# Moving four dense groups behind the last step, with a reordered softmax chain and three classes of late rows

## The chip, the cores and the metric

One core of a Trainium2 chip runs the whole program. The metric is device time in microseconds (us), the median of 3 runs. TensorE is called PE, VectorE DVE, ScalarE ACT, GpSimd POOL and SyncE SP.

## What is computed

The reference applies two graph layers to x (100000 x 128, f32), with 25000 edges sorted by destination, each under a residual and a layer norm:

```python
x = _layernorm(x + _L0_gnn_ref(x, edge_index, ...), axis=-1)   # messages, segment_sum, update
x = _layernorm(x + _L1_gnn_ref(x, edge_index, ...), axis=-1)   # 4 heads, softmax over the edges of a node
```

In the second layer each edge (and one loop per node) gets alpha = leaky_relu(a_src[src] + a_dst[dst]); a softmax over the edges of a destination gives e, and `out = segment_sum(h[src] * (e + 1), dst)`. Most of the 100000 nodes are the destination of no edge: for those the layers fold into one dense product per row and one norm. Only rows that are a destination need the graph part.

## The kernel before

**Dense groups.** x is cut into 196 groups of 512 rows (128 partitions x 4 rows). For a group, SP loads x (`load_x`, L482), PE transposes it into PSUM (`transpose_x`, L872), DVE or ACT copies that to SBUF (`keep_xt`, L1456; `keep_xt_d`, L1227), PE multiplies by a 256-column weight in two halves (`make_yz`, L888 and the bias L890), ACT takes squares and a root (`dense_stats`, L1134 and L1149), DVE forms the reciprocal and scales into `out_st` (`finish_dense`, L1472 and L1477; or `scale_of` on DVE, L1830, and `scale_rows` on ACT, L1246), and SP stores the group (`store_out`). Groups go through everything in the order of their numbers, and two PSUM banks (or four, in stages C, S and post) hold their products.

**Stages.** The edges lie as 128 partitions x 196, taken 4 columns at a step, 49 steps (`NV`) for a pass. Stage A (source rows), B (destination rows, first layer's end; one ACT instruction L1163 a step), C (46 steps: search for the source rows, two dense groups a step, and the gathers of POOL, L772), a softmax stretch S, and D (49 steps: weighted sums, totals on PE L1093, L1097, L1099, norms, one dense group a step in the first 48). Dense groups are dealt to stages by constants: 17 in A, `B_N = 19` in B, 2 in the gap, 92 in C, `S_N = 4` in S (`between`), 48 in D, and the rest, 14, behind D (`post`). The order on each engine is the order in which the code is written.

**Softmax chain.** DVE keeps alphas step by step in C (`alpha_add`, `alpha_leaky`, `alpha_max`), scans a running maximum per head in column ranges (`running_max` L1747, `first_max` L1754 and L1756), and behind step 45 handles the last 12 columns (L1839 to L1845), makes `f_max` (L1848), and trades edges between partitions through PE (L1070, L1071, L1074, L1075; counters `soft_dve`, `soft_pe`). ACT takes two exponentials (L1258, L1260) between two table loads (L1254, L1261). DVE then scans sums, trades them through PE (L1081, L1082), adds and inverts them for the first chunk of columns (`add_sums` L1899, `invert_sums` L1907) and brings weights to PSUM (L1943), which starts D. Later chunks (from steps 8, 24 and 40, `W_STARTS`) are prepared inside D's steps by `prepare_weights`: four heads of `add_sums` in each of two steps, two heads of `invert_sums` in each of the next two.

**Writing the destination rows.** The dense result of a destination row is overwritten by POOL's indirect scatter (L807, 4 a step), so a row may only be scattered when the dense group that covers it is stored. Rows are sorted by destination, so partitions below `early` go in D's own steps; the rest of the partitions are late rows: SP copies them to DRAM (`store_late`, L644), loads them packed (`load_late`, L678), and POOL scatters them at the end (L821). `wait_for_dense` (L788 to L791) reads from a table how many group stores a partition needs and waits for them. `LEVELS` gives, from a step on, `early` and the cut between the two late classes; the first class (2688 rows, 21 scatters) waits for the groups of partition 123, the second (896 rows, 7) for all. The very first row of each partition is written last (L826).

## Time and profile before

| | |
|---|---|
| median of 3 runs | 1214.19 us (1212.85 to 1214.42) |
| the profiled execution | 1213.39 us, its span 1211.7 us |
| PE busy | 1064.9 us, 88% |
| DVE, ACT, POOL busy | 79%, 67%, 66% |
| last dense group finished (L1477) | 1181.54 us |
| last scatter (L826) | 1200.67 us |

The span is the traced part of the execution; 1.7 us lie around it. Busy shares are means over stages with different limits, so the text goes stage by stage. A row of a timeline gives the start and length of one instruction (or of several merged, with their count), and in brackets how long its engine was idle before it and what it waited for. Matmuls overlap, so PE's rows run over each other's ends.

### The profile page before, as it was taken

The numbers are of one execution on the slowest core, as the hardware profiler recorded it, in microseconds if no ns is written. First come the engines' busy times: TensorE is split into PE (matmuls) and PEld (weight loads), VectorE is DVE, ScalarE is ACT, GpSimd is POOL, SyncE is SP. The second block draws the span as 40 slices with busy tenths as digits, with TensorE's granted clock in tenths as the row PEclk, the third lists the DMA queues.
The fourth block names the chain that finished last, engine by engine and source line by source line (L and its number), as shares of the span: only waits on it lengthen the run. The fifth ranks groups of instructions, "written<-read, shape, count | busy, mean of one in ns | idle before, by whom it ended". The sixth has DMA issues, their size and how long they took to land.

```text
span 1211.7 us, 24819 instructions
## 1 busy us (share of the span) xinstructions
PE 1064.9 (88%) x6613; PEld 847.5 (70%) x6666; DVE 961.8 (79%) x3670; ACT 809.3 (67%) x3384; POOL 794.3 (66%) x840
## 2 busy tenths in 40 slices
PE   2899999998989999997899999998699999999790
PEld 1898888887888888886677777776455555555460
DVE  6577778777888888886988888887789888888751
ACT  0455555554767776765788888887767777777770
POOL 6677777775667666641777777772147766677755
PEclk9999999999999999999999999998899999999985
DMA  2366665654777777766677778776489989989651
GB/s 81 92 182 172 171 167 159 178 161 122 237 228 234 229 240 230 229 207 205 195 221 232 231 226 234 227 211 218 136 267 279 289 260 283 281 269 279 206 200 37
DMA packets 191476, 251.56 MB, mean 208 GB/s; under 512 B 28931, under 2 KB 99568, under 8 KB 191337
## 3 DMA queue, kind: packets, MB, share of 16 engines
q1 hardware_dynamic: 165225, 210.88, 55.6%
q0 software_dynamic: 26112, 39.09, 13.2%
q8 instruction: 55, 0.90, 0.3%
q14 instruction: 84, 0.69, 0.2%
HBM read 144.63 MB, written 118.24 MB: 217 GB/s over the span
## 4 chain that ended last, share of the span: by engine, by line
PE 33%; DVE 29%; ACT 21%; issue 12%; DMA 2%; POOL 1%; SPq 0%; DVEq 0%; ACTq 0%; POOLq 0%
PE bank L888 11%; ACT squares L1134 10%; ACT squares_e L1134 4%; PE bank L872 4%; DVE out_st L1477 3%; PE bank L913 3%; DVE rows L1964 3%; DVE x_t L1456 3%; ACT rows L1284 3%; DVE delta L1617 3%; DVE rows L1954 3%; ACT root_z L1149 2%; PE bank L919 2%; PE bank L929 2%; DVE y_e L1624 2%
## 5 line engine op out<-in xcount | busy, mean ns | idle before, releaser
L888 PE MATMUL bank<-w_yz,x_t 128*128 128x256 f32 x1568 | 403.8, 387 | 8.3 <-DVE x_t L1456 5.5
L1134 ACT ACTIVATE squares<-bank 128x256 bf16<-128x256 f32 (+1 forms) x784 | 290.0, 376 | 75.6 <-PE bank L890 75.3
L888 PEld LDWEIGHTS bank<-w_yz,x_t 128*128 128x128 f32 x1568 | 271.6, 193 | 59.4 <-DVE x_t L1456 9.6
L772 POOL DMA_INDIRECT rows<-h_rows,q_i x196 | 197.6, 1008 | 95.4 <-issue 89.3
L807 POOL DMA_INDIRECT out<-rows,dst_inner x196 | 188.7, 963 | 103.6 <-issue 57.4
L729 POOL DMA_INDIRECT ring<-in_x,heads_all x196 | 186.9, 954 | 88.0 <-issue 49.0
L729 POOL DMA_INDIRECT ring<-in_x,src_i x196 | 185.6, 947 | 69.1 <-issue 65.1
L1477 DVE TENSOR_TENSOR out_st<-bank,s_z 128x256 f32<-128x256 f32 x384 | 162.9, 424 | 13.8 <-DVE s_z L1472 0.7
L1134 ACT ACTIVATION_READ_ACCUMULATOR squares<-bank 128x1 f32 (+1 forms) x784 | 157.6, 201 | 0.0
L872 PEld LDWEIGHTS bank<-ident,x_in 128*128 128x128 f32 (+1 forms) x784 | 91.2, 142 | 76.4 <-issue 66.8
L872 PE MATMUL bank<-ident,x_in 128*128 128x128 f32 (+1 forms) x784 | 120.8, 277 | 27.1 <-DVE x_t L1456 18.2
L1472 DVE RECIPROCAL s_z<-root_z 128x2 f32<-128x2 f32 x384 | 62.2, 162 | 89.5 <-ACT root_z L1149 84.2
L1149 ACT ACTIVATE root_z<-q_z,eps_col 128x2 f32<-128x2 f32 x392 | 115.9, 296 | 13.3 <-DVE s_z L1472 0.5
L890 PE MATMUL bank<-bias_z,ones_b 128*128 128x258 bf16 x392 | 108.9, 278 | 0.0
L1134 ACT ACTIVATE squares_e<-bank 128x128 bf16<-128x128 f32 x196 | 51.4, 277 | 81.6 <-PE bank L920 79.6
L1284 ACT ACTIVATE rows<-bank,shift,rstd 128x128 f32<-128x128 f32 x196 | 73.7, 461 | 23.1 <-DVE shift L2008 23.1
L997 PE MATMUL bank<-w_y,e_t 128*128 128x128 f32 x392 | 76.6, 277 | 2.7 <-DVE delta L1504 1.2
L998 PE MATMUL bank<-w_m,e_t 128*128 128x128 f32 x392 | 76.5, 277 | 0.0
L1456 DVE COPY x_t<-bank 128x512 f32<-128x512 f32 x98 | 66.6, 679 | 12.1 <-PE bank L872 12.0
L1545 DVE SCALAR_TENSOR_TENSOR bank<-bank,src_half,count_t 128x196 f32<-128x196 f32 x196 | 74.6, 421 | 0.0
L1490 DVE SCALAR_TENSOR_TENSOR rows<-rows,same,bank 128x128 f32<-128x128 f32 x195 | 67.6, 347 | 8.4 <-PE bank L913 3.0
L1186 ACT COPY x_t<-bank 128x512 f32<-128x512 f32 x49 | 28.7, 585 | 62.4 <-PE bank L896 62.4
(335 smaller groups left out, 2190.4 us busy)
## 6 DMA issues: line engine op xcount, KB each, us to landing
x_in<-in_x SPq DMA_DIRECT2D x195, 256.0 KB
out<-out_st SPq DMA_DIRECT2D x195, 256.0 KB
src_rows<-delta SPq DMA_DIRECT2D x49, 264.0 KB
rows<-src_rows SPq DMA_DIRECT2D x49, 264.0 KB
h_rows<-delta SPq DMA_DIRECT2D x49, 264.0 KB
node_rows<-node SPq DMA_DIRECT2D x49, 256.0 KB
ring<-node_rows SPq DMA_DIRECT2D x49, 256.0 KB, 3.6
sum_rows<-rows SPq DMA_DIRECT2D x49, 256.0 KB
```

Of the source, the lines that this page charges most:

```text
L729: pool.indirect_dma_start(dest, None, table, bass.IndirectOffsetOnAxis(ap=idx[:, t:t + 1], axis=0)).then_inc(landed, 16)
L772: pool.indirect_dma_start(rows[:, t, :], None, h_rows.rearrange("p (t c) -> (p t) c", c=HA), bass.IndirectOffsetOnAxis(ap=q_i[:, t:t + 1], ...
L807: pool.indirect_dma_start(out[:, :], bass.IndirectOffsetOnAxis(ap=dst_inner[0:early, t:t + 1], axis=0), rows[0:early, t, 0:D], None, bound ...
L872: mm = pe.transpose(bank[:, XT_BANK, j * P:j * P + parts], x_in[0:parts, k, j * D:(j + 1) * D], ident[0:parts, 0:parts])
L888: pe.matmul(bank[0:parts, b, j * 256:j * 256 + 256], x_t[:, k % 2, r:r + parts], w_yz[:, :], start=j == 0, stop=True, skip_group_check=True)
L890: pe.matmul(bank[0:parts, b, :].rearrange("p (j c) -> p j c", j=2)[:, :, D - 1:2 * D], ones_b[:, 0:parts], bias_z[:, :].rearrange("p (j c) ...
L997: pe.matmul(bank[:, 6, c], e_t[:, s % 2, c], w_y[:, :], start=False, stop=True, skip_group_check=True)
L1134: return nc.scalar.activation(squares_to, in_, ACT.Square, scale=float(D) ** -0.5, accum_out=out1)
L1149: nc.scalar.activation(root_z[0:parts, half, :], q_z[0:parts, half, :], ACT.Sqrt, bias=eps_col[0:parts, 1:2]).then_inc(root_done, 1)
L1284: last = nc.scalar.activation(rows[:, v * ST + j, 0:D], bank[:, 4 + v % 4, j * D:(j + 1) * D], ACT.Identity, bias=shift[:, v % 2, j:j + 1] ...
L1456: v_.tensor_copy(dst4, src4).then_inc(xt_ready, 1)
L1477: v_.tensor_tensor(o2, z2, s2, ALU.mult).then_inc(out_ready, 1)
```

## The change

Three dense groups leave stage B (19 to 16) and one leaves S (4 to 3); the four come behind D (14 to 18). The alphas of all 49 steps are done inside C's steps, the running maximum of columns 128 to 167 in step 43 and of the last 28 in step 45, ahead of a dense group's finish. PE, ACT and DVE take the softmax chain's steps ahead of dense work that was in front of them. The chunks' sums and inverses in D are spread over seven steps in halves. Behind D, DVE copies a group's transposed x before it finishes the group two in front. Late rows fall into three classes of 2432, 512 and 896 rows (19, 4 and 7 scatters); the first waits for the groups of partition 120, the second for those of partition 123, the third for all. SP stores three pieces of late rows a step where it stored two. POOL gets a drain ahead of its first wait for dense groups.

```diff
-LEVELS = ((0, 104, 123), (3, 105, 123), (19, 112, 123), (28, 112, 124), (46, 120, 124))
-LATE_N = (2688, 896)
+LEVELS = ((0, 100, 120, 123), (7, 105, 120, 123), (9, 105, 121, 123), (19, 110, 121, 123), (23, 112, 121, 123), (28, 112, 121, 124))
+LATE_N = (2432, 512, 896)
...
-    A_N, B_N, G_N, S_N = 17, 19, 2, 4
+    A_N, B_N, G_N, S_N = 17, 16, 2, 3
...
-            a, b = [max(0, w - 4 + max(0, w - 42)) for w in (v, v + 1)]
+            a, b = [max(0, w - 4 + max(0, w - 39)) for w in (v, v + 1)]
...
-            return node[:, c, :] if k == 1 else ring[:, c, :] if c < 4 else e_t[:, c - 4, :]
+            return node[:, c, :] if k == 2 else e_t[:, 1, :] if k == 1 else ring[:, c, :] if c < 4 else e_t[:, 0, :]
...
+            pool.drain()
...
-            pool.wait_ge(late_idx_loaded, 16 * 2)
-            for k in range(2):
-                if k == 0:
-                    wait_for_dense(len(LEVELS), LEVELS[-1][2])
+            pool.wait_ge(late_idx_loaded, 16 * 3)
+            for k in KINDS:
+                if k < 2:
+                    wait_for_dense(len(LEVELS) + k, LEVELS[-1][2 + k])
                 else:
                     for m in range(4):
                         pool.wait_ge(out_stored[m], 16 * (NG // 4))
...
             transpose_x(between[0])
-            make_yz(LAST_C)
-            transpose_x(between[1])
             pe.wait_ge(soft_dve, SOFT_EDGES)
             pe.transpose(bank[0:H, 4, 0:P], f_max[:, :], ident[:, :])
             pe.transpose(bank[0:H, 4, P:2 * P], node_a[:, H:2 * H, T - 1], ident[:, :]).then_inc(soft_pe, 1)
-            make_yz(between[0], (0,))
+            make_yz(LAST_C, (0,))
             pe.wait_ge(soft_dve, SOFT_TURNED)
             pe.transpose(bank[:, 5, 0:H], going_up[0:H, 0:P], ident[0:H, 0:H])
             pe.transpose(bank[:, 5, H:2 * H], going_down[0:H, 1:P + 1], ident[0:H, 0:H]).then_inc(soft_pe, 1)
-            make_yz(between[0], (1,))
+            make_yz(LAST_C, (1,))
+            transpose_x(between[1])
+            make_yz(between[0])
             transpose_x(between[2])
             make_yz(between[1])
-            transpose_x(between[3])
             pe.wait_ge(soft_dve, SOFT_SUMS)
             pe.matmul(bank[:, 5, 2 * H:3 * H], carry_from[:, :], hD[:, :, T - 1], start=True, stop=True)
             pe.matmul(bank[:, 5, 3 * H:4 * H], back_from[:, :], hA[:, :, 0], start=True, stop=True).then_inc(soft_pe, 1)
             make_yz(between[2])
-            make_yz(between[3])
...
             transpose_x(post[0])
-            for g in post[1:]:
-                transpose_x(g)
-                make_yz(prior(g))
-            make_yz(post[-1])
+            transpose_x(post[1])
+            for g, ahead_of_it in zip(post, post[2:] + [None, None]):
+                make_yz(g)
+                if ahead_of_it is not None:
+                    transpose_x(ahead_of_it)
...
             keep_xt_d(between[1])
-            dense_stats(between[0])
-            scale_rows(between[0])
             nc.scalar.activation(eps_col[:, 2:3], eps_col[:, 0:1], ACT.Exp)
 
 
@@ -1259,10 +1259,11 @@
             act.wait_ge(soft_dve, SOFT_EXP2)
             nc.scalar.activation(hC[:, :, :], hC[:, :, :], ACT.Exp).then_inc(soft_act, 1)
             nc.scalar.activation(eps_col[:, 3:4], eps_col[:, 0:1], ACT.Sqrt, bias=eps_col[:, 1:2])
+            dense_stats(between[0])
+            scale_rows(between[0])
             keep_xt_d(between[2])
             dense_stats(between[1])
             scale_rows(between[1])
-            keep_xt_d(between[3])
             dense_stats(between[2])
             scale_rows(between[2])
...
-                    if v == 0:
-                        dense_stats(between[3])
-                        scale_rows(between[3])
...
+                if v == C_STEPS - 1:
+                    running_max(168, T)
+                    first_max(2, 168, T)
+                    soft(v_.tensor_reduce(f_max[:, :], f_part[:, :, :].rearrange("p k h -> p h k"), AX.X, ALU.max), wait=False)
+                    assert chain["soft"] == SOFT_EDGES
                 finish_dense(prior(gs[1]))
...
-                if v == C_STEPS - 1:
-                    running_max(128, C_STEPS * ST)
-                    first_max(1, 128, C_STEPS * ST)
+                if v == 43:
+                    running_max(128, 168)
+                    first_max(1, 128, 168)
...
-            rest_t = bass.ds(C_STEPS * ST, T - C_STEPS * ST)
...
-            running_max(C_STEPS * ST, T)
-            first_max(2, C_STEPS * ST, T)
-            soft(v_.tensor_reduce(f_max[:, :], f_part[:, :, :].rearrange("p k h -> p h k"), AX.X, ALU.max), wait=False)
-            assert chain["soft"] == SOFT_EDGES
-            finish_dense(LAST_C)
...
-            scale_of(between[0])
...
+            finish_dense(LAST_C)
...
-            scale_of(between[1])
+            scale_of(between[0])
...
-                    if v == v0 - 6:
-                        add_sums(c, in_first, 0)
-                    if v == v0 - 5:
-                        add_sums(c, in_tail, H)
-                    if v == v0 - 4:
-                        invert_sums(c, slice(0, 2))
-                    if v == v0 - 3:
-                        invert_sums(c, slice(2, H))
+                    if v0 - 8 <= v < v0 - 6:
+                        add_sums(c, in_first, 0, range(2 * (v - v0 + 8), 2 * (v - v0 + 9)))
+                    if v0 - 6 <= v < v0 - 4:
+                        add_sums(c, in_tail, H, range(2 * (v - v0 + 6), 2 * (v - v0 + 7)))
+                    if v0 - 5 <= v < v0 - 1:
+                        invert_sums(c, slice(v - v0 + 5, v - v0 + 6))
...
             invert_sums(0, slice(0, H))
+            scale_of(between[1])
...
-                keep_xt(g)
-                finish_dense(prior(g))
-            finish_dense(post[-1])
+            keep_xt(post[1])
+            for g, ahead_of_it in zip(post, post[2:] + [None, None]):
+                if ahead_of_it is not None:
+                    keep_xt(ahead_of_it)
+                finish_dense(g)
...
```

In `step_a`, `store_late` and `load_late` of SP the loops over `range(2)` become loops over three classes.

Where instructions move: first DVE at the end of step 45 and behind it, before (the first two rows are the second half of a dense group's finish; L1747 to L1756 is the running maximum, L1839 to L1845 the alphas of the last 12 columns):

```order
L1472 RECIPROCAL s_z<-root_z 128x2
L1477 TENSOR_TENSOR out_st<-bank,s_z 128x256
L1747 SCALAR_TENSOR_TENSOR heads_all<-heads_all 128x56 x4
L1754 TENSOR_TENSOR x_t<-heads_all 128x224
L1756 TENSOR_REDUCE f_part<-x_t 128x4
L1839 TENSOR_TENSOR heads_all<-rows,heads_all 128x4x12
L1842 SCALAR_TENSOR_TENSOR heads_all<-heads_all 128x4x12
L1845 TENSOR_TENSOR heads_all<-heads_all 128x4x12
L1747 SCALAR_TENSOR_TENSOR heads_all<-heads_all 128x12 x4
L1754 TENSOR_TENSOR x_t<-heads_all 128x48
L1756 TENSOR_REDUCE f_part<-x_t 128x4
L1848 TENSOR_REDUCE f_max<-f_part 128x4
```

and now (the first four rows are alphas, L1470 and L1475 the finish, L1745 to L1754 the running maximum):

```order
L1771 TENSOR_TENSOR heads_all<-heads_all 128x4x4
L1759 TENSOR_TENSOR heads_all<-rows,heads_all 128x4x4
L1765 SCALAR_TENSOR_TENSOR heads_all<-heads_all 128x4x4
L1771 TENSOR_TENSOR heads_all<-heads_all 128x4x4
L1745 SCALAR_TENSOR_TENSOR heads_all<-heads_all 128x28 x4
L1752 TENSOR_TENSOR x_t<-heads_all 128x112
L1754 TENSOR_REDUCE f_part<-x_t 128x4
L1808 TENSOR_REDUCE f_max<-f_part 128x4
L1470 RECIPROCAL s_z<-root_z 128x2
L1475 TENSOR_TENSOR out_st<-bank,s_z 128x256
L1470 RECIPROCAL s_z<-root_z 128x2
L1475 TENSOR_TENSOR out_st<-bank,s_z 128x256
```

`f_max` stood behind the finish of a group and now stands ahead of it, and its running maximum has 28 columns where there were 56 and 12.

ACT at the exponentials, before (L1134, L1149 and L1246 are the statistics and the scaling of a group in S; L1227 copies transposed x):

```order
L1227 COPY x_t<-bank 128x512
L1134 ACTIVATE squares,q_z<-bank 128x256 x2
L1149 ACTIVATE root_z<-q_z,eps_col 128x2
L1134 ACTIVATE squares,q_z<-bank 128x256 x2
L1149 ACTIVATE root_z<-q_z,eps_col 128x2
L1246 ACTIVATE out_st<-bank,s_z 128x128 x4
L1254 ACT_TABLE_LOAD
L1254 ACTIVATE eps_col<-eps_col 128x1
L1258 ACTIVATE heads_all<-heads_all 128x784
L1260 ACTIVATE heads_all<-heads_all 128x784
L1261 ACT_TABLE_LOAD
L1261 ACTIVATE eps_col<-eps_col 128x1
```

and now:

```order
L1229 COPY x_t<-bank 128x512
L1254 ACT_TABLE_LOAD
L1254 ACTIVATE eps_col<-eps_col 128x1
L1258 ACTIVATE heads_all<-heads_all 128x784
L1260 ACTIVATE heads_all<-heads_all 128x784
L1261 ACT_TABLE_LOAD
L1261 ACTIVATE eps_col<-eps_col 128x1
L1136 ACTIVATE squares,q_z<-bank 128x256 x2
L1151 ACTIVATE root_z<-q_z,eps_col 128x2
L1136 ACTIVATE squares,q_z<-bank 128x256 x2
L1151 ACTIVATE root_z<-q_z,eps_col 128x2
L1248 ACTIVATE out_st<-bank,s_z 128x128 x4
```

The group that stood between the copy and the exponentials' table load now stands behind the second table load.

POOL behind D, before (L821 are the late scatters; TENSOR_LOAD to TENSOR_TENSOR is one `wait_for_dense`):

```order
L807 DMA out<-rows,dst_inner 100000x128 x8
L801 DMA y_e<-sum_rows,first_at 128x128
L807 DMA out<-rows,dst_inner 100000x128 x4
L788 TENSOR_LOAD groups_due
L788 ISA x2
L791 TENSOR_TENSOR due_f<-ident 128x1
L821 DMA out<-ring,late_i 100000x128 x16
L821 DMA out<-e_t,late_i 100000x128 x5
L821 DMA out<-node,late_i 100000x128 x7
L826 DMA out<-x_t,first_write 100000x128
```

and now (L824):

```order
L810 DMA out<-rows,dst_inner 100000x128 x4
L791 TENSOR_LOAD groups_due
L791 ISA x2
L794 TENSOR_TENSOR due_f<-ident 128x1
L824 DMA out<-ring,late_i 100000x128 x16
L824 DMA out<-e_t,late_i 100000x128 x3
L791 TENSOR_LOAD groups_due
L791 ISA x2
L794 TENSOR_TENSOR due_f<-ident 128x1
L824 DMA out<-e_t,late_i 100000x128 x4
L824 DMA out<-node,late_i 100000x128 x7
L829 DMA out<-x_t,first_write 100000x128
```

The first late class has 19 scatters and its own wait, and a second wait stands ahead of the next 4.

## Rows read from the trace of the kernel before

**Rows 1.** Windows: softmax gap, D; stretch, length, PE, PEld, DVE, ACT, POOL, clock, DMA.

```profile
837.00:863.00 26.00, 17.36 (x68) 12.87 (x67) 21.37 (x63) 17.27 (x58) 0.19 (x1) 0.74 0.44 142
877.00:1131.00 254.00, 244.74 (x920) 136.03 (x918) 224.68 (x831) 193.40 (x712) 169.76 (x180) 1.00 0.89 272
```

**Rows 2.** Timeline, ACT, stage B, L1163 once a step; start, length, instruction, [idle before].

```profile
348.28 0.30 ACT L1163 ACTIVATE root_e<-ms_e,eps_col 128x4 f32<-128x4 f32 x1
...
359.76 0.30 ACT L1163 ACTIVATE root_e<-ms_e,eps_col 128x4 f32<-128x4 f32 x1
...
375.95 0.30 ACT L1163 ACTIVATE root_e<-ms_e,eps_col 128x4 f32<-128x4 f32 x1
```

**Rows 3.** Timeline, DVE, end of C to the first weights.

```profile
836.45 1.00 DVE L1747 TENSOR_TENSOR_SCAN heads_all<-heads_all 128x56 f32<-128x56 f32 x4
...
840.26 0.17 DVE L1848 TENSOR_REDUCE f_max<-f_part 128x4 f32<-128x12 f32 x1
...
843.34 0.22 DVE L1858 TENSOR_SCALAR carry<-bank,gate 128x4 f32<-128x4 f32 x1 [1.22 <-PE bank L1075]
...
846.85 0.18 DVE L1830 RECIPROCAL s_z<-root_z 128x4 f32<-128x4 f32 x1 [1.01 <-ACT root_z L1149]
...
850.63 1.94 DVE L1879 TENSOR_TENSOR_SCAN heads_all<-same,heads_all 128x196 f32<-128x196 f32 x4 [0.40 <-ACT heads_all L1258]
...
859.53 0.50 DVE L1943 TENSOR_TENSOR bank<-heads_all 128x128 f32<-128x128 f32 x2
```

**Rows 4.** Timeline, PE, the softmax gap and the second product of D.

```profile
840.48 0.37 PE L1070 MATMUL bank<-ident,f_max 128*4 128x128 f32 x1 [2.59 <-DVE f_max L1848]
...
875.07 1.10 PE L888 MATMUL bank<-w_yz,x_t 128*128 128x256 f32 x4 [2.56 <-DVE out_st L1477]
```

**Rows 5.** Timeline, ACT, first steps of D.

```profile
867.55 0.36 ACT L1134 ACTIVATE squares<-bank 128x256 bf16<-128x256 f32 x1
...
870.12 1.14 ACT L1246 ACTIVATE out_st<-bank,s_z 128x128 f32<-128x128 f32 x4 [0.37 <-DVE s_z L1830]
```

**Rows 6.** Timeline, PE L1097, one a step of D: six steps to a chunk, two quiet ones.

```profile
965.35 1.02 PE L1097 MATMUL bank<-delta,ident 128*128 128x512 f32 x2
...
1000.75 1.12 PE L1097 MATMUL bank<-delta,ident 128*128 128x512 f32 x2 [0.59 <-DVE delta L1972]
...
1022.18 1.07 PE L1097 MATMUL bank<-delta,ident 128*128 128x512 f32 x2
...
1032.89 1.07 PE L1097 MATMUL bank<-delta,ident 128*128 128x512 f32 x2
```

**Rows 7.** Timeline, PE and DVE, behind the last step.

```profile
1151.73 1.11 PE L872 MATMUL bank<-ident,x_in 128*128 128x128 f32 x4 [3.38 <-DMA x_in<-in_x]
1152.64 1.91 PE L888 MATMUL bank<-w_yz,x_t 128*128 128x256 f32 x4
...
1158.47 0.68 DVE L1456 COPY x_t<-bank 128x512 f32<-128x512 f32 x1
...
1162.22 0.63 PE L872 MATMUL bank<-ident,x_in 128*128 128x128 f32 x4 [0.29 <-DVE x_t L1456]
...
1164.64 0.60 PE L872 MATMUL bank<-ident,x_in 128*128 128x128 f32 x4
...
1166.66 0.68 DVE L1456 COPY x_t<-bank 128x512 f32<-128x512 f32 x1
...
1167.48 0.63 PE L872 MATMUL bank<-ident,x_in 128*128 128x128 f32 x4 [0.29 <-DVE x_t L1456]
```

**Rows 8.** Chain of waits, the last dense store: start, length, what.

```profile
1181.98 1.88 DMA out<-out_st
```

**Rows 9.** Timeline, POOL, behind the main scatter.

```profile
1163.73 0.19 POOL L791 TENSOR_TENSOR due_f<-ident 128x1 f32<-128x1 f32 x1 [10.00 <-DMA out<-out_st]
1164.42 1.03 POOL L821 DMA_INDIRECT out<-ring,late_i  x1 [0.50 <-issue]
...
1200.67 0.99 POOL L826 DMA_INDIRECT out<-x_t,first_write  x1 [0.30 <-issue]
```

More of the change, by code:

```diff
@@ L73, in build @@
     POST_N = NG - D0 - D_DENSE
-    assert D_DENSE < NV and POST_N == 14
+    assert D_DENSE < NV and POST_N == 18
     assert D == P and T == NV * ST and N == FULL * GROUP + TAIL * J and NG == 4 * NV
@@ L80, in build @@
     LT = [n // LP for n in LATE_N]
-    late_parts, at = [], [0, LATE_N[0]]
-    for (v0, early, last), v1 in zip(LEVELS, [level[0] for level in LEVELS[1:]] + [NV]):
-        late_parts.append((v0, v1, (early, last, P), tuple(at)))
-        at = [at[k] + (late_parts[-1][2][k + 1] - late_parts[-1][2][k]) * (v1 - v0) * ST for k in range(2)]
-    assert at == [LATE_N[0], sum(LATE_N)] and all(n == t * LP for n, t in zip(LATE_N, LT)) and LT[0] <= 6 * ST and LT[1] <= 2 * ST
+    KINDS = range(3)
+    late_parts, at = [], [sum(LATE_N[:k]) for k in KINDS]
+    for (v0, *cuts), v1 in zip(LEVELS, [level[0] for level in LEVELS[1:]] + [NV]):
+        late_parts.append((v0, v1, (*cuts, P), tuple(at)))
+        at = [at[k] + (late_parts[-1][2][k + 1] - late_parts[-1][2][k]) * (v1 - v0) * ST for k in KINDS]
+    assert at == [sum(LATE_N[:k + 1]) for k in KINDS] and all(n == t * LP for n, t in zip(LATE_N, LT))
+    assert LT[0] <= 5 * ST and LT[1] <= ST and LT[2] <= 2 * ST
     EDGES_LAST = E - (P - 1) * T
@@ L545, in _ @@
             store_hs(NV - 1)
-            sp.wait_ge(late_idx_saved, 16 * 2 * len(late_parts))
-            for k in range(2):
-                sp.dma_start(late_i[0:LP, k * LT[0]:k * LT[0] + LT[k]], late_region(late_idx, k)).then_inc(late_idx_loaded, 16)
+            sp.wait_ge(late_idx_saved, 16 * 3 * len(late_parts))
+            for k in KINDS:
+                sp.dma_start(late_i[0:LP, sum(LT[:k]):sum(LT[:k + 1])], late_region(late_idx, k)).then_inc(late_idx_loaded, 16)
             def store_node(v, i, s):
@@ L642, in store_late @@
                 part = late_part(v)
-                for k in range(2):
+                for k in KINDS:
                     sp.dma_start(step_cols(late_of(late_rows, part, k), v - part[0]).rearrange("q (t d) -> q t d", d=D),
@@ L673, in load_late @@
                 sp.wait_ge(parts_made, NV)
-                sp.wait_ge(late_saved, 16 * 2 * NV)
-                for k in range(2):
+                sp.wait_ge(late_saved, 16 * 3 * NV)
+                for k in KINDS:
                     for c in range(-(-LT[k] // ST)):
@@ L809, in _ @@
                                             ).then_inc(out_scattered, 16)
-            pool.wait_ge(late_idx_loaded, 16 * 2)
-            for k in range(2):
-                if k == 0:
-                    wait_for_dense(len(LEVELS), LEVELS[-1][2])
+            pool.wait_ge(late_idx_loaded, 16 * 3)
+            for k in KINDS:
+                if k < 2:
+                    wait_for_dense(len(LEVELS) + k, LEVELS[-1][2 + k])
                 else:
@@ L820, in _ @@
                 for i in range(LT[k]):
-                    pool.indirect_dma_start(out[:, :], bass.IndirectOffsetOnAxis(ap=late_i[0:LP, k * LT[0] + i:k * LT[0] + i + 1],
+                    pool.indirect_dma_start(out[:, :], bass.IndirectOffsetOnAxis(ap=late_i[0:LP, sum(LT[:k]) + i:sum(LT[:k]) + i + 1],
                                                                                  axis=0),
@@ L1091, in total_x1 @@
                 if v in (2, 3):
-                    pe.wait_ge(out_ready, 2 * between[-1][0] + v - 1)
+                    pe.wait_ge(out_ready, 2 * between[1][0] + v - 1)
                 pe.matmul(bank[:, 4 + s, :], ident[:, :], ring[:, s, :], start=True, stop=False)
@@ L1891, in _, with add_sums @@
             assert chain["soft"] == SOFT_W
-            def add_sums(c, mask, first_head):
+            def add_sums(c, mask, first_head, heads_now=range(H)):
                 a, b = w_chunk(c)
                 dve.wait_ge(soft_dve, chain["soft"])
-                for h in range(H):
+                for h in heads_now:
                     k = first_head + h
@@ L2018, in step_d @@
                     self_part(v, s)
-                    if v < 2:
-                        scale_of(between[2 + v])
+                    if v == 0:
+                        scale_of(between[2])
                     edge_sum(v, 2)
```

20 lines of the change are left out of this document (5 added, 15 removed).

## The prediction

> **What bounds the kernel now.** Read the windows by stage first, then inside each stretch the timeline of the engine that waits. In D, PE is busy 244.7 of 254.0 us with the full clock granted, while DVE has 224.7 [rows 1]: PE sets D's pace, and dense groups cost their PE time there. Stage B has steps with and without a dense group, so what a group costs is read off its steps. In the softmax gap PE is busy 17.4 of 26.0 us at a mean granted clock of 0.74 [rows 1]: DVE's chain sets the end, and PE's wait for `f_max` is 2.59 us [rows 4]. Behind D, two limits alternate: PE, which feeds the 14 groups, and POOL, which waits 10.00 us for a dense store and then scatters without a break from 1164.42 to its last start at 1200.67 [rows 9]. That last stretch is 28 scatters at 1.295 us. The last store leaves at 1181.98 and takes 1.88 us [rows 8], long before the 7 scatters that need it come up. So before, the dense groups behind D had slack, and POOL's late start set the end.
>
> I count against the profiled execution, 1213.39 us with a span of 1211.7. The median of the runs shown is 0.80 above it.
>
> **Stage B, three groups fewer.** From 348.28 to 359.76 are two steps with one group, 11.48 us, and from there to 375.95 three steps with one group, 16.19 us [rows 2]. So a plain step takes 4.71 and a group adds 2.06. With 19 groups in 49 steps these two patterns alternate, 27.67 for five steps; with 16 every third step has one, 16.19 for three. Over 48 steps that is 265.6 against 259.0: **-6.6 us**. Bounds: three groups at the 2.06 they add, -6.2, and three at their PE time of 2.42 (below), -7.3.
>
> **Softmax chain, up to the first weights.** Before, from the first running maximum at 836.45 to the weights at 859.53 are 23.1 us [rows 3].
> - The maximum of 56 columns with its two `first_max` steps (1.00 us and what follows, to 838.3) goes into step 43, where DVE has room. The last 12 columns and their alphas, up to `f_max` at 840.26, become one scan of 28 columns. Between the scans of 12 and 56 columns I put it and its reductions at 1.4 us. Together -2.4.
> - DVE waits 1.22 us for PE's turn [rows 3], since half a product stands ahead of it on PE. `f_max` now comes ahead of a group's finish, so PE runs that half while DVE finishes the group: about 0.4 of the wait stays, -0.8.
> - The wait of 1.01 for `between[0]`'s root [rows 3] leaves the chain, as its statistics go behind the exponentials on ACT: -1.0. DVE's wait of 0.40 for the first exponential is filled with the finish of LAST_C: -0.4. The second group's reciprocal and its wait now stand ahead of the weights: +0.5.
>
> Sum **-4.1**. Bounds: the first item alone, -2.4, and -6 if PE keeps its clock through the gap (each half product saves half of 1.91 us, [rows 7]). What is late next is still DVE. In C the extra work hides in DVE's waits for ACT; without that cover it would be 1.8 us (836.45 to 838.3).
>
> **Start of D.** The fourth group of S kept ACT from 867.55 to the end of its scaling (870.12 + 1.14), 3.7 us with the wait for DVE in it [rows 5], ahead of the first step's normalised rows and the statistics of D's first group. PE then waited 2.56 us at 875.07 [rows 4]. Without it ACT is ready 3.7 us sooner. DVE is late next: half of the next chunk's sums, two heads a step, come into these first steps. I take **-2.8**. Bounds: 0, if DVE's norms set that point anyway, and -3.7.
>
> **Weight chunks in D.** Two quiet steps take 10.71 us, the six steps into a 64-column chunk 35.40, which is 3.27 above three quiet pairs [rows 6]. There are two such chunks and one of 36 columns. The work stays the same; spread over seven steps it meets DVE's slack (12% of D, [rows 1]) more often. About 1 us a chunk comes back, less at the short one: **-2.5**. Bounds: 0, and -8 if all of it hides.
>
> **Behind D.** The same SP queue loads the sixth group's x late: PE waits 3.38 us for it and goes on at half clock, 1.91 us for half a product and 1.11 for a group's transposes that take 0.63 later, at 1162.22 [rows 7]. A clean group takes 2.42 (1162.22 to 1164.64), but every second one waits 0.29 for DVE's copy, so two take 5.26 (to 1167.48) [rows 7]. The new DVE order copies a group's x ahead of finishing the one two in front, so I take 2.42 for all. From 1151.73 the ten groups left took 30.2 us to the store: 4.8 for the first at half clock, nine at 2.63 and 1.7 of statistics and finish. Fourteen take 4.8 + 13 x 2.42 + 1.7 = 38.0. Four more late stores of SP ahead of that load, mostly hidden in waits, add 0.6. The last store then leaves 8.4 later in this frame, at 1190.4, lands at 1192.3, and seven scatters at 1.295 put the last one at 1201.4, against 1200.67: **+0.8**. POOL is no bound: its first class needs only groups stored in D, so it starts at about 1154 without the 10.00 us wait, and 23 scatters end near 1184, ahead of that store. Bounds: +3.5 if the pace stays at 2.63, and -5 if the wait for x goes. Moving POOL's work earlier is worth 10 us there, and the four groups eat it.
>
> **The copies beside POOL.** POOL now scatters while DVE copies in all of this stretch. A copy takes 0.68 us with POOL idle (1158.47) and 0.68 with POOL scattering (1166.66) [rows 7], so I add nothing. The Trainium skill, SBUF — State Buffer, section "Who interferes with whom", says that a copy of VectorE can enter a mode that takes ports shared with GpSimd, and whichever comes second is blocked; here the trace does not show it. By that rule it is the third rival.
>
> The third late store is one more SP issue a step; PE has no wait for a load in D's rows, so it costs nothing, and 0.4 us a step if that cover were gone. The drain stands where POOL waits for D to start: nothing.
>
> **Sum:** -6.6 - 4.1 - 2.8 - 2.5 + 0.8 = -15.2, so 1198.2 for an execution like the profiled one and **1199.0** as a median.
>
> **Rivals.**
> - *The groups come back whole.* D's start is set by DVE, the chunks cost the same, and the pace behind D stays 2.63: -6.6 - 4.1 + 3.5 = -7.2, 1207.0. For it: DVE has 88% of D, and its total work is the same. Against it: the 2.56 us wait ends with a group whose statistics stood behind the removed one.
> - *The late load goes.* If the sixth group's x lands in time, PE keeps its clock behind D: -15.2 - 5 = -20, 1194.0. Against it: the queue order on SP is the same.
> - *Copies and scatters block each other.* Thirteen copies behind D each waiting out a scatter of 1.03 us [rows 9] add 13.4: -1.8, 1212.4, within what can be told. The two copies above speak against it.
> - *Slower: PE stays at half clock behind D.* PE's wait for the sixth group's x gets longer, as its work ahead of it is done sooner. It fell to 1.2 GHz there for two groups before. A group at half clock costs 2.4 us more; more than six further groups at it (15.2 / 2.4) turn the gain around, and ten make it +8.8, 1223.0. Against it: PE is nearly without pause behind the wait, and the rows show it back at full speed by 1162 [rows 7]. The Trainium skill's page TensorE: Matmul & The Clock Gate, section "What's actually happening", calls the throttled state the default, which activity releases.
>
> **How the numbers follow.** Forecast 0.60, groups whole 0.22, late load gone 0.10, copies 0.03, half clock 0.05. A measurement of this kernel tells about 0.2%, 2.4 us. Faster is the first three, 0.92; the copies are the same, 0.03; slower 0.05. For the range: the shallow ends of the terms, which take in the first rival, give 1208, and the second rival with a little more from the chunks gives 1192.5. The last two rivals and deeper sums stay outside.
>
> **What would show it.** In the new profile: L1163's successor every 5.40 us on the mean; `f_max` followed within 18.9 us by the first weights (19.3 before); no wait above 2 us at D's second product; six steps ahead of a chunk under 34.5 us; POOL's first late scatter right behind the main ones, then a pause of about 8 us before the last eight; groups behind D 2.42 us apart. I am wrong if the pause is missing (then POOL still sets the end), if the stretch behind D is longer by over 12 us, or if B's steps do not shorten.

## The result, and the profile after

| | before | after |
|---|---|---|
| median | 1213.59 us (1212.85 to 1214.42, 4 runs) | 1202.97 us (1202.65 to 1203.19, 4 runs) |
| ratio | | 0.9912 (95% interval 0.9895 to 0.9929) |
| profiled execution, its span | 1213.39, 1211.7 | 1203.04, 1201.3 |

The kernel is 10.6 us faster, where the prediction's sum took off 15.2, to 1199.0 (range 1192.5 to 1208.0). The two traces, cut at the same instructions, give the span's 10.4 us stage by stage:

| stretch | before | after | change | predicted |
|---|---|---|---|---|
| start to B's first ACT root | 291.82 | 293.22 | +1.4 | 0 |
| B, first to last root | 266.43 | 259.91 | -6.5 | -6.6 |
| B's last root to `f_max`, to the first weights | 282.01 + 19.27 | 277.67 + 18.08 | -5.5 | -4.1 |
| first weights to D's third step | 18.42 | 16.57 | -1.9 | -2.8 |
| D's third step to its last | 253.53 | 252.19 | -1.3 | -2.5 |
| D's last step to the start of the last scatter | 69.19 | 71.31 | +2.1 | +0.8 |
| last scatter to the end of the span | 11.03 | 12.35 | +1.3 | 0 |

The 1.4 us in the first row is mostly scatter between executions: the same code reached B's first root at 291.6 to 292.7 in the profiled runs of the variants below. The third row scatters too: in the eight other profiles with the same code up to there, B's last root to `f_max` is 277.6 to 279.1, so the -5.5 may be up to 1.4 too large.

Stage B, in the timeline of ACT (the successor of [rows 2], three steps apart, one group among them):

```profile
342.62 0.30 ACT L1165 ACTIVATE root_e<-ms_e,eps_col 128x4 f32<-128x4 f32 x1
...
358.83 0.30 ACT L1165 ACTIVATE root_e<-ms_e,eps_col 128x4 f32<-128x4 f32 x1
```

16.21 us, against 16.19 in [rows 2]: a step costs what it did, and the pattern with one group in three steps now holds all through B.

The softmax chain, in the timeline of DVE (against [rows 3]):

```profile
829.38 0.78 DVE L1745 TENSOR_TENSOR_SCAN heads_all<-heads_all 128x28 f32<-128x28 f32 x4
...
830.80 0.17 DVE L1808 TENSOR_REDUCE f_max<-f_part 128x4 f32<-128x12 f32 x1
830.88 0.16 DVE L1470 RECIPROCAL s_z<-root_z 128x2 f32<-128x2 f32 x1
...
833.03 0.22 DVE L1845 TENSOR_SCALAR carry<-bank,gate 128x4 f32<-128x4 f32 x1 [0.38 <-PE bank L1076]
...
838.81 0.16 DVE L1470 RECIPROCAL s_z<-root_z 128x2 f32<-128x2 f32 x1
...
845.96 0.17 DVE L1877 COPY carry<-bank 128x8 f32<-128x8 f32 x1 [1.11 <-PE bank L1084]
```

From the last scan to `f_max` are 1.42 us where 3.81 stood (836.45 to 840.26). Behind `f_max` (830.88) now comes the finish of a group that stood ahead of the scans before, 1.2 us more off the way to `f_max`. It is still on DVE's way to the weights: the finish that stood behind `f_max` before now follows at 838.81, and takes 1.07 us there where a wait of 0.40 was [rows 3]. The wait for PE's turn fell from 1.22 to 0.38. In its place before, DVE's finish behind `f_max` and PE's half product ahead of the turn:

```profile
840.35 0.16 DVE L1472 RECIPROCAL s_z<-root_z 128x2 f32<-128x2 f32 x1
...
840.86 1.91 PE L888 MATMUL bank<-w_yz,x_t 128*128 128x256 f32 x4
```

and the half product now:

```profile
831.24 1.03 PE L891 MATMUL bank<-w_yz,x_t 128*128 128x256 f32 x4
```

The clock granted for it was 0.50 before and 1.00 now, behind an idle time of 2.59 and of 1.50 us. It takes 0.88 us less, and the wait lost 0.84. Of eleven profiles with this order and 1.50 us of idle time, nine ran the half product at the full clock, and two, of experiments 5 and 8, at 1.2 GHz for all or most of it. There the wait is back, in experiment 5:

```profile
830.27 1.91 PE L891 MATMUL bank<-w_yz,x_t 128*128 128x256 f32 x4
...
832.74 0.22 DVE L1845 TENSOR_SCALAR carry<-bank,gate 128x4 f32<-128x4 f32 x1 [1.15 <-PE bank L1076]
```

So this fall goes with PE's clock and not with the order.

Behind D, PE's timeline (against [rows 7]):

```profile
1139.24 1.11 PE L875 MATMUL bank<-ident,x_in 128*128 128x128 f32 x4 [6.60 <-DMA x_in<-in_x]
...
1140.14 1.91 PE L891 MATMUL bank<-w_yz,x_t 128*128 128x256 f32 x4
...
1146.75 0.60 PE L875 MATMUL bank<-ident,x_in 128*128 128x128 f32 x4
...
1149.13 0.60 PE L875 MATMUL bank<-ident,x_in 128*128 128x128 f32 x4
```

Groups now follow each other in 2.38 us (1146.75 to 1149.13), but the wait for x has grown from 3.38 to 6.60. SP's DMA issues ahead of that load, and the load itself in the chain of waits:

```profile
1127.05 0.36 SPq L484 DMA_DIRECT2D x_in<-in_x  x1
1128.31 1.77 SPq L680 DMA_DIRECT2D ring<-late_rows  x4
1130.13 0.91 SPq L680 DMA_DIRECT2D e_t<-late_rows  x2
1131.08 1.19 SPq L680 DMA_DIRECT2D node<-late_rows  x2
1132.31 0.44 SPq L495 DMA_DIRECT2D out<-out_st  x1
1132.80 0.46 SPq L484 DMA_DIRECT2D x_in<-in_x  x1
```

```profile
1132.80 6.39 DMA x_in<-in_x
...
1177.37 1.78 DMA out<-out_st
```

The x load is issued at 1132.80, when PE has just run out of work (1139.24 less 6.60 is 1132.64), behind eight loads of late rows, and lands 6.39 us later. The last dense store leaves at 1177.37 and takes 1.78. POOL's timeline (against [rows 9]):

```profile
1139.07 0.22 POOL L794 TENSOR_TENSOR due_f<-ident 128x1 f32<-128x1 f32 x1
1139.44 1.02 POOL L824 DMA_INDIRECT out<-ring,late_i  x1 [0.16 <-issue]
...
1180.02 0.97 POOL L824 DMA_INDIRECT out<-node,late_i  x1 [11.20 <-DMA out<-out_st]
...
1188.95 0.97 POOL L829 DMA_INDIRECT out<-x_t,first_write  x1 [0.30 <-issue]
```

The wait of 10.00 us ahead of the first late scatter is gone. In its place POOL waits 11.20 us ahead of the last class, for the last dense store: the dense groups set the end now.

### The profile page after: what moved, and what is told of

Read it like the earlier page. It is cut to its first block, busy times and chain, and to the rows that moved or that the text cites. A ratio compares the mean times of both kernels' runs of the same rounds, so it can differ in the third digit from the quotient of the medians.

```text
span 1201.3 us, 24948 instructions
## 1 busy us (share of the span) xinstructions
PE 1065.0 (89%) x6666; PEld 845.6 (70%) x6666; DVE 961.7 (80%) x3686; ACT 809.2 (67%) x3379; POOL 797.6 (66%) x843
## 4 chain that ended last, share of the span: by engine, by line
PE 31%; DVE 31%; ACT 19%; issue 12%; POOL 3%; DMA 2%; SPq 1%; DVEq 0%; POOLq 0%; ACTq 0%
PE bank L891 11%; ACT squares L1136 9%; PE bank L875 4%; ACT squares_e L1136 4%; DVE rows L1950 3%; DVE delta L1615 3%; DVE out_st L1475 3%; ACT rows L1285 3%; DVE rows L1940 3%; DVE x_t L1454 2%; ACT root_z L1151 2%; POOL ring L731 2%; DVE y_e L1622 2%; DVE s_z L1470 2%; PE bank L922 2%
## 5 line engine op out<-in xcount | busy, mean ns | idle before, releaser
L1475 DVE TENSOR_TENSOR out_st<-bank,s_z 128x256 f32<-128x256 f32 (+1 forms) x386 | 163.9, 425 | 13.4
L1470 DVE RECIPROCAL s_z<-root_z 128x2 f32<-128x2 f32 (+1 forms) x386 | 62.2, 161 | 70.4 <-ACT root_z L1151 62.3
L1454 DVE COPY x_t<-bank 128x512 f32<-128x512 f32 (+1 forms) x99 | 67.4, 681 | 27.9 <-PE bank L875 27.9
```

The lines of the kernel that those rows point to most:

```text
L1454: v_.tensor_copy(dst4, src4).then_inc(xt_ready, 1)
L1470: v_.reciprocal(s_z[0:parts, half, :], root_z[0:parts, half, :]).then_inc(s_made, 1)
L1475: v_.tensor_tensor(o2, z2, s2, ALU.mult).then_inc(out_ready, 1)
```

## The experiments

Each is the changed kernel with one edit, unless it says otherwise. Ratios are to the kernel before, measured on the same chip (its medians there are 1212.7 to 1214.1); the changed kernel stands at 0.9912.

**1. x ahead of the late rows.** SP's order behind D:

```diff
-            load_x(ahead(post[0]))
-            for v in range(NV - 4, NV):
-                store_late(v)
-            load_x(ahead(post[1]))
-            load_late()
-            store_out(post[0])
+            for g, v in zip(post, range(NV - 4, NV - 1)):
+                load_x(ahead(g))
+                store_late(v)
+            store_out(post[0])
+            store_late(NV - 1)
+            load_x(ahead(post[3]))
+            store_out(post[1])
+            late = load_late()
...
                     load_x(ahead(g))
+                next(late, None)
```

> From the changed kernel, SP behind D: x of the next four groups goes between the last stores of late rows, and the eight loads of late rows go two at a time behind x loads instead of all at once ahead of the seventh group's x. Theory (PE's wait of 6.60 us at 1139.24 is SP's queue: the x load is issued late and lands behind 1.9 MB of late rows): the wait and the half clock after it (about 2.3 us) go, the last dense store leaves some 9 us earlier, the end with it: about 1194, and POOL, with 31 scatters of 1.285 us from 1139.4, is just short of being the bound. Rival (the transfers share one bandwidth, so the wait only moves to another group): a wait of 3 to 6 us for x in a later group, 1200 to 1203.

1196.08 us, 0.986 (0.9842 to 0.9878). PE's rows behind D show no wait for x but this:

```profile
1142.54 0.66 PE L881 MATMUL bank<-ident,x_in 128*128 128x128 f32 x4 [0.59 <-DMA x_in<-in_x]
```

and the last group finishes at 1168.12 instead of 1176.92. The x that PE waited for, the sixth group's, is now issued at 1123.81, and a later x load still takes as long to land as before:

```profile
1123.81 0.36 SPq L484 DMA_DIRECT2D x_in<-in_x  x1
```

```profile
1135.68 6.81 DMA x_in<-in_x
```

The theory holds: 8.8 us lay in SP's order, and the rival's wait of 3 to 6 us in a later group did not come. What the order changes is when x is issued, 9 us sooner, and not how long a load takes behind late rows. The end moved by 6.9 only, as POOL now waits for its own late rows and is the bound:

```profile
1143.22 1.01 POOL L830 DMA_INDIRECT out<-ring,late_i  x1 [4.17 <-DMA e_t<-late_rows]
```

**2. Three groups back to B.** `B_N = 19`, 15 behind D:

```diff
-A_N, B_N, G_N, S_N = 17, 16, 2, 3
+A_N, B_N, G_N, S_N = 17, 19, 2, 3
```

> From the changed kernel: three dense groups back from behind D to stage B (B_N 19, 15 behind D), all else kept. Theory (the dense stores behind D set the end now, so a group costs there what it saved in B): B grows by 6.5 us, behind D three groups at 2.39 us fall away, 7.2: 1202 to 1203, no difference from the changed kernel. Rival (fewer groups in B is what gave the gain, POOL sets the end behind D): 6.5 us slower than the changed kernel, about 1209.5.

1203.43 us, 0.9915 (0.9898 to 0.9931): no difference. B is 265.96 long, 6.05 more than with 16, and the last group finishes 51.33 behind D's last step instead of 59.28. PE's wait for x and POOL's for the last store:

```profile
1147.73 1.11 PE L875 MATMUL bank<-ident,x_in 128*128 128x128 f32 x4 [6.67 <-DMA x_in<-in_x]
```

```profile
1180.49 0.97 POOL L824 DMA_INDIRECT out<-node,late_i  x1 [3.24 <-DMA out<-out_st]
```

Behind D the three groups cost 7.95 us (2.65 each), more than B saves; the rest of the difference lies between, where C is 2.8 and D's start 2.0 us longer in this profile and D 1.2 shorter. So moving three groups from B behind D gave nothing by itself.

**3. POOL's first class waits as before.**

```diff
-wait_for_dense(len(LEVELS) + k, LEVELS[-1][2 + k])
+wait_for_dense(len(LEVELS) + k, LEVELS[-1][3])
```

> From the changed kernel: the first class of late rows waits for the groups of the same partition as the second, as the first of two classes did before. Theory (POOL's early start is what pays for the groups behind D): POOL waits from 1139 until the group that covers partition 123 is stored, some seven groups ahead of the last, about 1162.5; then 30 scatters of 1.285 us to 1201: 1214 to 1216, slower than before. Rival (POOL had room behind D in any case): 1203 to 1205.

1215.25 us, 1.0021 (1.0011 to 1.0030): slower than before. The first late scatter and the last one:

```profile
1161.03 1.01 POOL L824 DMA_INDIRECT out<-ring,late_i  x1 [0.49 <-issue]
...
1200.64 0.97 POOL L829 DMA_INDIRECT out<-x_t,first_write  x1 [0.30 <-issue]
```

POOL's late start set the end before; unless the first class waits for fewer groups, the change gains nothing at all.

**4. The order behind D as before**, on PE and DVE:

```diff
+            for g in post[1:]:
+                transpose_x(g)
+                make_yz(prior(g))
...
+            for g in post[1:]:
+                keep_xt(g)
+                finish_dense(prior(g))
```

> From the changed kernel: PE's and DVE's order behind D as before (a group's copy behind the finish of the group in front). Theory (every second copy comes 0.29 us or more late, 2.63 us a group instead of 2.39; the groups ahead of the wait for x hide theirs in it): 12 groups at 0.24 us, about 3 us slower than the changed kernel, 1206. Rival (the order makes no difference, the pace is PE's own): 1203.

1205.33 us, 0.9930 (0.9913 to 0.9947), 2.4 us slower by the medians, though the two intervals overlap. The pairs of [rows 7] are back:

```profile
1147.08 0.63 PE L875 MATMUL bank<-ident,x_in 128*128 128x128 f32 x4 [0.21 <-DVE x_t L1453]
1149.56 0.63 PE L875 MATMUL bank<-ident,x_in 128*128 128x128 f32 x4
1152.35 0.63 PE L875 MATMUL bank<-ident,x_in 128*128 128x128 f32 x4 [0.21 <-DVE x_t L1453]
```

5.27 us for two groups, 2.64 each. PE's wait for x is 4.73 here instead of 6.60, so the last group finishes 61.03 us behind D's last step against 59.28.

**5. Weight chunks as before.** `prepare_weights` with its four steps:

```diff
-                    if v0 - 8 <= v < v0 - 6:
-                        add_sums(c, in_first, 0, range(2 * (v - v0 + 8), 2 * (v - v0 + 9)))
+                    if v == v0 - 6:
+                        add_sums(c, in_first, 0)
...
```

> From the changed kernel: the sums and inverses of D's later weight chunks as before, four heads and two heads at a time in four steps. Theory by the prediction (spreading them over seven steps was worth 2.5 us): D is 2.5 us longer, 1205.5. Theory by the two traces (D from its third step to its end is 253.5 before and 252.2 after): 1.3 us longer at most, 1203 to 1204.3. Rival (DVE has no more room in seven steps than in four): D as long as in the changed kernel, 1203.

1203.73 us, 0.9922 (0.9909 to 0.9936): not to be told from the changed kernel. The trace tells more: D from its third step is 253.44 long, 1.25 more. Six steps to the second chunk, there and in the changed kernel:

```profile
951.79 1.02 PE L1098 MATMUL bank<-delta,ident 128*128 128x512 f32 x2
...
987.22 1.12 PE L1098 MATMUL bank<-delta,ident 128*128 128x512 f32 x2 [0.63 <-DVE delta L1960]
```

```profile
952.52 1.13 PE L1098 MATMUL bank<-delta,ident 128*128 128x512 f32 x2
...
987.21 1.13 PE L1098 MATMUL bank<-delta,ident 128*128 128x512 f32 x2 [0.63 <-DVE delta L1958]
```

35.43 and 34.69. The work starts two steps sooner now, so the steps ahead of these six are longer: over ten steps to 997.94 it is 56.84 and 56.52. A third of a microsecond a chunk is saved there, not one.

**6. Late alphas as before.** The alphas of the last three steps and their running maximum behind step 45:

```diff
-a, b = [max(0, w - 4 + max(0, w - 39)) for w in (v, v + 1)]
+a, b = [max(0, w - 4 + max(0, w - 42)) for w in (v, v + 1)]
...
+            v_.tensor_tensor(hD[:, :, rest_t], rows[:, rest_t, D:HA].rearrange("p t h -> p h t"), hA[:, :, rest_t], ALU.add
```

> From the changed kernel: the alphas of the last three steps and the running maximum of the last columns behind step 45 again, as before; the order of the dense work stays new. Theory (all of it lies on DVE's chain to the maxima, as the prediction priced it): 2.4 us later at the maxima and at the end, 1205.4. Rival (C's steps 40 to 45 pay for the alphas that are taken into them, so that little is won): under 1 us, 1203 to 1204.

1207.56 us, 0.9959 (0.9944 to 0.9973): 4.6 us slower, more than either theory. From the first long scan to `f_max`:

```profile
829.15 1.00 DVE L1745 TENSOR_TENSOR_SCAN heads_all<-heads_all 128x56 f32<-128x56 f32 x4
...
832.97 0.17 DVE L1846 TENSOR_REDUCE f_max<-f_part 128x4 f32<-128x12 f32 x1
```

3.82 us instead of 1.42, and the finish of a group (two reciprocals and products from 827.95 on) stands ahead of the scan again. From B's first root to `f_max` are 541.34 us against 537.58, 3.8 more (2.0 to 4.2 against all profiles with the new alphas and 16 groups in B, 537.1 to 539.3). The weights come another 0.8 later, as PE, idle for 4.97 us ahead of `f_max`, ran the half product behind it at half clock, 1.91 us.

**7. The order of the dense work in the softmax stretch as before**, on PE, ACT and DVE, with three groups:

```diff
-make_yz(LAST_C, (0,))
+make_yz(between[0], (0,))
...
+            dense_stats(between[0])
+            scale_rows(between[0])
             nc.scalar.activation(eps_col[:, 2:3], eps_col[:, 0:1], ACT.Exp)
```

> From the changed kernel: PE, ACT and DVE take the dense work of the softmax stretch in the order of before, with the three groups of now; alphas stay new. Theory by the prediction (DVE's waits for PE's turn and for the root come back): from the maxima to the first weights 1.7 us more, and the end with it, 1204.7. By the two traces (19.27 us before, 18.08 after): 1.2 us, 1204.2. Rival (what leaves the chain returns as later statistics at D's start): 1203.

1203.17 us, 0.9916 (0.9903 to 0.9929): no difference. The first weights and D's third step:

```profile
848.65 0.30 DVE L1929 TENSOR_TENSOR bank<-heads_all 128x128 f32<-128x128 f32 x1
```

```profile
864.10 1.02 PE L1098 MATMUL bank<-delta,ident 128*128 128x512 f32 x2
```

`f_max` to the weights takes 18.91, 0.83 more, and the weights to D's third step 15.45, 1.12 less. The wait for PE's turn is 0.37 in this order too, at the full clock. The rival holds: what the new order takes off the chain comes back as statistics and products at D's start.

**8. A fourth group in the softmax stretch**, 17 behind D, with PE's, ACT's and DVE's lines for `between[3]`:

```diff
-A_N, B_N, G_N, S_N = 17, 16, 2, 3
+A_N, B_N, G_N, S_N = 17, 16, 2, 4
```

> From the changed kernel: one dense group back from behind D to the softmax stretch, as its fourth, with 17 behind D. Theory by the prediction (it delays D's start by 2.8 us through ACT, and is worth 2.39 us behind D): 0.4 us slower, 1203.4, with D's first two steps 2.8 us longer. By the two traces (from the first weights to D's third step 18.4 us before and 16.6 after): 0.5 us faster, 1202.5. Rival (the fourth group is free in the stretch, since PE waits there anyway): 2.4 us faster, 1200.6.

1203.95 us, 0.9923 (0.9908 to 0.9937): no difference, so the group is not free. The weights to D's third step take 19.88, 3.3 more, and PE's wait of [rows 4] is back:

```profile
865.46 1.10 PE L891 MATMUL bank<-w_yz,x_t 128*128 128x256 f32 x4 [2.57 <-DVE out_st L1481]
```

Behind D it saves 3.0 (56.30 against 59.28 to the last finish). The weights also come 0.6 later behind `f_max`, at half clock as in experiment 5, and the rest of D is 0.8 longer.

**9. Without POOL's drain.**

```diff
-            pool.drain()
```

> From the changed kernel: POOL's drain ahead of its first wait for dense groups left out. In every run with the new kernel the span ends 12.4 us behind the start of the last scatter, before it was 11.0. Theory (the drain has a part in the program's end): 11.0 again, 1201.6. Rival (it is of the third class, one more semaphore and one more wait read from a table, or of the program's size): 12.4 still, 1203.

1203.04 us, 0.9912 (0.9896 to 0.9928). The span is 1202.4 and the last scatter starts at 1190.04: 12.4 still.

**10. Late rows sooner.** From experiment 1:

```diff
-            store_out(post[0])
             store_late(NV - 1)
             load_x(ahead(post[3]))
-            store_out(post[1])
+            store_out(post[0])
             late = load_late()
```

with three, two, one and two late loads ahead of an x load, and each dense store a group later.

> From the kernel with x loads ahead of late rows: the last store of late rows ahead of the first store behind D, and the late loads three, two, one and two at a time, a group earlier. Theory (in that run POOL waited 4.17 us at 1143.22 for its first class to land and never again, so the end moves with it until the last dense store takes over, 1168.1 + 2.6 + 7 scatters of 1.285 ahead of the last): the last scatter 2.3 us earlier, 1193.8. Rival (the late loads and the x loads share what the DMA engines give, so PE waits for x by as much): 1196.

1192.93 us, 0.9836 (0.9822 to 0.9850): the fastest here, 10.0 us below the changed kernel and a little better than the theory. POOL:

```profile
1138.80 1.02 POOL L830 DMA_INDIRECT out<-ring,late_i  x1 [0.16 <-issue]
...
1169.88 0.97 POOL L830 DMA_INDIRECT out<-node,late_i  x1 [0.94 <-DMA out<-out_st]
...
1178.83 0.97 POOL L835 DMA_INDIRECT out<-x_t,first_write  x1 [0.30 <-issue]
```

It neither waits for its rows nor, by more than 0.94 us, for the dense stores: the two limits are level.

**11. One group more behind D and a shorter last class**, on experiment 10:

```diff
-LATE_N = (2432, 512, 896)
+LATE_N = (2432, 896, 512)
-A_N, B_N, G_N, S_N = 17, 16, 2, 3
+A_N, B_N, G_N, S_N = 17, 15, 2, 3
```

> As the run before it, with one more group moved from stage B behind D (15 in B, 19 behind D) and the late classes 19, 7 and 4 scatters (the last for partitions 125 and up) where they were 19, 4 and 7. Theory (with the last class short POOL is the bound, its 31 scatters follow D's end, and D ends 2.06 us earlier): 1.5 to 2 us faster than the run before it, 1192. Rival (the dense stores are still the bound behind D, a group costs there 2.39): the same as the run before it, 1193.8 to 1194.1.

1195.94 us, 0.9850 (0.9834 to 0.9867), its runs from 1192.65 to 1196.98: not faster. B is 2.26 shorter (257.99), but in the profiled run C is 3.88 longer (281.47 against 277.59). Windows of C's first stretch, in experiment 10 and here (the granted clock is the number ahead of the last two):

```profile
570.00:580.00 10.00, 7.93 (x50) 6.39 (x49) 9.22 (x33) 7.58 (x32) 7.56 (x9) 1.00 0.52 159
580.00:590.00 10.00, 9.70 (x59) 7.70 (x57) 8.94 (x35) 7.80 (x36) 8.17 (x7) 1.00 0.67 212
```

```profile
570.00:580.00 10.00, 7.85 (x48) 6.44 (x47) 8.82 (x32) 7.40 (x32) 7.87 (x8) 0.94 0.56 168
580.00:590.00 10.00, 9.79 (x55) 7.85 (x54) 7.48 (x30) 7.05 (x31) 7.75 (x8) 0.89 0.57 175
```

So the time does not answer its question: PE ran part of these steps at 1.2 GHz. C's first copy of x comes 1.3 us later behind B's last root, its third another 1.7, and that is never made up. POOL also waited 2.84 us for the second class's stores, so it was not the only bound, as the theory had it. From D's last step to the last scatter are 63.75 us against 61.83 in experiment 10, so but for 0.3 what B saves comes back there in this profile. Whether the edit alone would pay stays open.

**12. One semaphore fewer**, on experiment 10: the first two late classes count on one, and late loads go three, three and two at a time.

```diff
-sems("late_loaded", 3)
+sems("late_loaded", 2)
```

> From the tenth run's kernel: the first two late classes count their loads on one semaphore, two in all as before the change, and the late loads go three, three and two at a time. Read by itself: the time from the start of the last scatter to the end of the span, 11.0 us before and 12.4 in every run since. Theory (the added semaphore costs it at the program's end): 11.0 to 11.2, and 1191.6 in all. Rival (it is not the semaphore): 12.4, and 1192.9, as the tenth run.

1194.65 us, 0.9841 (0.9828 to 0.9855). The span is 1192.9, the last scatter starts at 1180.55: 12.35 still. It is not the semaphore either.

## Why the prediction was right, and where it was not

The direction, the bound that takes over, B and the pace behind D were right; four terms were mis-sized, and one stretch was not looked at.

- **B** was right: -6.5 against -6.6.
- **The softmax chain** came out at -5.5 against -4.1, in part by scatter. The step "together -2.4" counted the scans and alphas, 3.81 to 1.42, and left out that `f_max` now also goes ahead of the finish of a group, 1.2 us; experiment 6 puts the whole edit at 3.8 to `f_max`, and at 4.6 with the 0.8 of PE's half clock behind it. The other items, 1.7 net, came to 1.2, and not for the reasons given. The 0.8 for PE's turn was luck: a finish stood behind `f_max` before as well (840.35), and the wait fell as PE's half product ran at the full clock. The two items on `between[0]`'s root and the first exponential, 1.4 together, came to 0.4, since LAST_C's finish put into the wait of 0.40 takes 1.07. At equal clock the new order is worth 0.8 in the chain, and D's start gave that back (experiment 7).
- **The start of D:** taking the fourth group out of S is worth the 2.8 that was given for it. Experiment 8 shows 3.3 with the new order, and with the old order 15.45 (experiment 7) stands against 18.42 before, with the chunks' work spread anew as well. The 1.9 seen is what the reordered statistics leave of it. The sum took the order's gain without its return.
- **Weight chunks:** -1.3, about half of the -2.5, and experiment 5 shows the same 1.25. The six steps ahead of a chunk take 34.69 where the forecast's sign was under 34.5. Why spreading the work does not save more is not shown.
- **Behind D:** the pace was right (2.38 against 2.42 predicted), with 38.13 us from the end of PE's wait to the last store against 38.0, and POOL's pause came, 11.20 us where some 8 were forecast. Two things lie above the forecast. PE's wait ended 0.75 later than "add 0.6" allowed (21.60 behind D's last step, before 20.25). And the last scatter starts 9.80 behind the last store's landing, where the forecast had seven times 1.295, 0.73 less: the first of them starts only 0.87 behind the landing.
- **The end of the span:** the last scatter is followed by 12.4 us in all 13 profiled executions with the new code, against 11.03 in the one with the kernel before. The whole difference lies in one instruction, the drain that POOL runs at the end of the program. By source line, before and after (shortest, median and longest in ns, then the first and last start):

```profile
L94 POOLq DRAIN  x1: 8242/8242/8242, 1203.2 to 1203.2; - x1
```

```profile
L96 POOLq DRAIN  x1: 9620/9620/9620, 1191.5 to 1191.5; - x1
```

It takes 9.62 or 9.63 in all 13. Neither the drain that was added in the middle of the program nor the third semaphore makes it longer. Two more late scatters than before (30 for 28), the second wait read from the table and the program's length were not tested, so the cause stays open.

Of the rivals, "the groups come back whole" missed on each of its three conditions, though 4 of the 8 us between it and the forecast came back by other ways. "The late load goes" was the right place to look: it did not go by this change, but experiments 1 and 10 took it out, for 8.8 us of PE's time. The slower rival saw rightly that the wait grows, to 6.60, but the half clock lasted one group: half a product takes 1.91 us at 1140.14 and 1.03 at 1144.80. In the kernel before it was one group too, and not two: 1.91 at 1152.64 [rows 7], 1.12 at 1157.34. The Trainium skill, TensorE: Matmul & The Clock Gate, section "What's actually happening", has activity release the throttled state; the trace agrees, with 1.91 behind 6.60 us of idle time and 1.03 once PE had worked again.

The third rival fell. DVE's copies behind D take the same with POOL scattering beside them all the time, as [rows 7] show with and without:

```profile
1166.50 0.69 DVE L1454 COPY x_t<-bank 128x512 f32<-128x512 f32 x1 [0.64 <-PE bank L875]
```

Where the gain came from, then: the softmax chain with its alphas (about 4 by experiment 6), POOL's third class (some 12 us by experiment 3), and the order behind D (about 2 by experiment 4). These do not add up to the gain, as each was taken out of the changed kernel alone. The third class alone, in the kernel before, was not run. An estimate from [rows 8] and [rows 9]: the last store lands at 1183.86, and seven scatters at 1.295 behind it start the last one at 1192.9 instead of 1200.67, so some 7 of the 10.6 us might have come from it alone. The three groups taken out of B cost behind D what they saved, and one out of S too (experiments 2 and 8). By this reasoning they pay only while POOL, and not the last dense store, sets the end; no run shows that.

## What to carry to other kernels

When work moves behind the last step, write down which chain ends last there after the move, and price the moved work on that chain: here the dense stores had time to spare while POOL came late, and a group cost 2.6 to 3.0 us once POOL came early (experiments 2 and 8). A load that feeds the busiest engine must not stand in a queue behind bulk loads that nobody needs yet: putting x first and the late rows in pieces was worth nearly as much as the whole change (10.0 us and 10.6). When an instruction is moved ahead on a chain, count what it overtakes, and look at the next stage for what was pushed back.

## What was not expected of the hardware

A 256 KB load of x took 6.39 us to land behind eight loads of late rows, while a dense store of 256 KB took 2.6 us (the median of those that the profile follows). The eight land in the order of their issue, from 1132.2 to 1137.7, and x behind them at 1139.2. The Trainium skill, DMA: Bandwidth & Descriptors, section "Queues, rings and completion order", says that on each DMA engine one issuing engine's descriptors are consumed in ring order; that agrees with this order of landing. PE's wait went when x was issued 9 us sooner (experiment 1), though a load of x behind late rows took 6.81 us there too.

At the start of C, whose code is the same in experiments 10 and 11, PE had the full clock in one execution and a granted 0.94 and 0.89 in the same two stretches of the other, behind a wait of 4.66 and of 4.87 us. That costs 1.7 us there, nearly what moving a group is worth, so one profile of such a move settles little. Experiment 2 has 0.85 and 0.98 in its 20 us from 577.92 on; as both runs also changed the number of groups in B, whether that or the execution lowers the clock is not shown.
